# One kernel, 33,926 instructions: the block between the experts and the second attention is merged away, its loads and splits move into the experts, and the side jobs of the second attention take another order

## The chip, the cores and the metric

The kernel runs on one core of a Trainium2 chip. The time is device microseconds of one launch, from the first instruction to the last. Three runs of the kernel before gave 1608.82, 1603.83 and 1608.78 us (median 1608.78). A fourth execution was taken with the hardware profiler and is the source of every row below.

## What is computed

Two layers, each a gated cross-attention and a gated mixture of experts, on 16 sequences of 100 tokens with 256 features, and 16 contexts of 361 rows. All numbers are float32.

```
x = x + tanh(g_xattn[0]) * L0_attention(layernorm(x), ctx, ctx)      # 16 heads of 64
x = x + tanh(g_ffn[0])   * L0_experts(layernorm(x))                  # 8 experts of 1024, gelu, the best 2 of each token
x = x + tanh(g_xattn[1]) * L1_attention(layernorm(x), ctx, ctx, mask) # 16 heads of 16
x = x + tanh(g_ffn[1])   * L1_experts(layernorm(x))                  # 8 experts of 256, silu, the best 2, and a shared one
```

In the second attention `logits = q @ k / sqrt(16) + mask * -1e9`, then a softmax over 361 keys, times the values, times `Wo`, plus `bo`.

## The kernel before

**Precision.** Matrix products are made of float32 split in two parts: `hi` is the value rounded to the engine's fast format, `lo` the rest. A product is three matmuls (`three_pass`, L103 to L105). So each weight and each activation is split before it is used: a cast on ScalarE (ACT) makes `hi`, a subtraction on GpSimd (POOL) or VectorE (DVE) makes `lo`.

**Blocks.** The program is a row of blocks: `prepare`, `attention0`, `experts0`, `close_layer0`, `attention1`, `experts1`. Each block ends with a barrier of all engines. In a block each engine has its own list of instructions in program order, and semaphores tie the lists together. An engine whose next instruction waits does nothing else.

**experts0.** The tokens are sorted by expert into 20 tiles of 256 rows. A tile has 8 steps k = 0 to 7. A step is six matmuls to the hidden layer (`hidden_of`) and, two steps late, six to the output (`output_of`). The weights of tile m+1 are split while tile m is computed: they come in four pieces of 128 x 1024; ACT casts them behind its steps 0, 2, 3 and 5 (`high_of(m + 1, ...)`), POOL subtracts pieces 0, 1 and 3, DVE piece 2. The PE list waits ahead of the first matmul of a tile for the `lo` of pieces 0 and 1. POOL's list is a loop over the tiles *whose weights it subtracts*, ACT's a loop over the tiles *that are computed*; the first is one tile ahead of the second. Each raw piece has two buffers, and SP loads the next piece into one when its `lo` is done. The last tile's rows are stored to DRAM (`moe_y_scratch`), and SP waits for that before the block ends.

**close_layer0.** This block gathers the experts' outputs for batches 0 and 1 with indirect DMAs of POOL (`closing.gather`), adds them to `x` (`add_half`, `add_rest`), takes mean and variance (`new_stats`), the inverse root on POOL (`root`), normalizes (`norm`), turns the rows on the PE and splits the result into `xnormT`. Beside it SP loads the mask, context 0, the four weights and the bias of the second attention (`inputs.load`), ACT and POOL or DVE split them, DVE zeroes `keys_stacked` (128 x 2896, twice), POOL marks a row of ones and ACT fills `queries_stacked` from it, and PE takes the value bias through `Wo`.

**attention1.** A prologue makes keys 0 (job K, two of them), queries (Q, for batches 0 and 1 together), values (V, three), keys 1 and the normalized x of batch 2 (XC). SP stores keys and queries to DRAM and loads them back in another layout (`stack_keys`, `stack_queries`, six DMAs each); the first scores wait for that. Then come 16 batches in pairs, each of 16 head steps h = 0 to 15. A head step is a score matmul, a maximum on DVE, an exponent on ACT, a turn of the probabilities three steps later, and every fourth step the product with the values. Side jobs for other batches stand between the steps, as `side_jobs1` lists them: K makes keys two batches ahead, V values one ahead, XC and XT turn a normalized x, RB spreads the inverse sums, OP is the output projection. They share two PSUM banks in turn (`BANKS`), so each job waits until the job two before it has been read: K, Q, XT and XC by ACT and then DVE, V by ACT, RB and OP by DVE. The raw context has one buffer: SP may load the next one when both splits of the last are done. Both are at h = 12 of each batch (`SPLIT_AT`).

## Time and profile before

| | us |
|---|---|
| runs, median (lowest to highest) | 1608.78 (1603.83 to 1608.82) |
| the profiled execution, its own time | 1607.64 |
| its span, first to last instruction | 1605.9 |
| PE busy in the span | 1408.6 |
| DVE, ACT, POOL busy | 988.0, 902.3, 495.3 |
| mean granted clock of the PE | 0.951 of full |

The span in 40 slices of 40.15 us each: the busy tenths of PE, and the clock that it was granted in tenths of full speed.

```profile
PE   1899999999999999972899999368999999649998
...
PEclk9999999999999999985899999679999999769999
```

Count the slices from 0. Slices 1 to 16 are the first attention, 19 to 24 the experts of layer 0, 27 to 33 the second attention, 36 to 39 the last experts. Where a block ends PE goes low and its clock with it: at 17 and 18, at 25 and 26, at 34 and 35. The dip at 25 and 26 is the place of this change: from the end of the experts at 1011 us to the first scores at 1065. DVE and ACT are less busy than the PE everywhere, but a lower share over a whole stage doesn't say that they are never late in it.

### The profile page before, as it was taken

The page shows a single profiled execution, that of the slowest core. Times are in us where ns is not written, and L with a number is a line of the kernel's source. Part 1 is how long each engine was busy: PE and PEld are TensorE (multiplying, and loading weights), DVE is VectorE, ACT ScalarE, POOL GpSimd, SP SyncE. Part 2 cuts the span into 40 slices and gives each one's busy share as a digit, 9 for nine tenths or more (in the row PEclk, how much of TensorE's full clock was granted, in tenths as well). Part 3 has the DMA queues.
Part 4 walks back from the last instruction along what each step waited for, and adds up shares of the span by engine and source line. Part 5 has one row for each costly group of instructions (what it writes and reads, how often), then busy time and mean ns, then how long its engine had stood idle before and what let it go on. Part 6 is the DMA issues. An engine that isn't in the chain of part 4 may idle for free. (4 is left out here: it accounts for less than half of the span.)

```text
span 1605.9 us, 33926 instructions
## 1 busy us (share of the span) xinstructions
PE 1408.6 (88%) x12036; PEld 1265.0 (79%) x12036; DVE 988.0 (62%) x2337; ACT 902.3 (56%) x2314; POOL 495.3 (31%) x529
## 2 busy tenths in 40 slices
PE   1899999999999999972899999368999999649998
PEld 0678888888888888862799999268888888549997
DVE  5556666666666666663344444347888887566666
ACT  3355555555555555530888888257788888432222
POOL 4112222222222222222656655523333332130000
PEclk9999999999999999985899999679999999769999
DMA  5211111110101011001867663298887876141100
GB/s 164 96 37 37 41 41 42 37 42 30 44 31 44 28 41 42 7 6 31 299 225 245 229 230 123 83 169 151 150 151 150 151 146 113 52 150 42 52 11 21
DMA packets 100331, 151.85 MB, mean 95 GB/s; under 512 B 25942, under 2 KB 86942, under 8 KB 99878
## 3 DMA queue, kind: packets, MB, share of 16 engines
q1 hardware_dynamic: 96070, 143.11, 33.7%
q0 software_dynamic: 4096, 6.57, 1.5%
q8 instruction: 99, 1.62, 0.4%
q14 instruction: 66, 0.54, 0.1%
HBM read 124.24 MB, written 41.91 MB: 103 GB/s over the span
## 5 line engine op out<-in xcount | busy, mean ns | idle before, releaser
L972 ACT ACTIVATE a_probs<-a_ps_scores,a_minus_max 100x361 f32<-100x361 f32 x256 | 143.9, 562 | 186.7 <-DVE a_minus_max L1035 186.7
L1035 DVE TENSOR_REDUCE a_minus_max<-a_ps_scores 100x2 f32<-100x722 f32 x128 | 116.3, 909 | 107.1 <-PE a_ps_scores L850 106.2
L1612 DVE TENSOR_REDUCE a_minus_max<-a_ps_scores 100x1 f32<-100x361 f32 x256 | 133.7, 526 | 52.9 <-PE a_ps_scores L1432 52.3
L1542 ACT ACTIVATE a_probs<-a_ps_scores,a_minus_max 100x361 f32<-100x361 f32 x256 | 147.6, 577 | 31.4 <-DVE a_minus_max L1612 31.0
L1042 DVE COPY a_probsT<-a_ps_probsT 121x600 f32<-121x600 f32 x128 | 100.2, 783 | 94.8 <-PE a_ps_probsT L859 92.7
L859 PE MATMUL a_ps_probsT<-identity,a_probs 100*121 100x100 f32 x768 | 130.9, 280 | 0.9 <-DVE a_probsT L1042 0.8
L103 PE MATMUL a_ps_ring<-a_ctxT_hi,a_wk_hi 128*128 128x362 f32 x320 | 119.7, 374 | 12.1 <-PEq L91 5.4
L859 PEld LDWEIGHTS a_ps_probsT<-identity,a_probs 100*121 100x121 f32 x768 | 106.7, 184 | 25.1 <-issue 17.4
L1441 PE MATMUL a_ps_probsT<-identity,a_probs 100*121 100x100 f32 x768 | 121.2, 266 | 0.8 <-DVE a_probsT L1618 0.5
L1441 PEld LDWEIGHTS a_ps_probsT<-identity,a_probs 100*121 100x121 f32 x768 | 117.5, 187 | 3.8 <-issue 3.3
L103 PE MATMUL a_ps_ring<-a_wv_hi,a_ctxT_hi 128*121 128x512 f32 (+1 forms) x288 | 113.4, 394 | 0.7 <-DVE a_kT_lo L1632 0.3
L2508 ACT ACTIVATE e_hidden<-e_ps_hidden,bias_cols 128x400 f32<-128x400 f32 x72 | 42.8, 595 | 119.6 <-PE e_ps_hidden L105 119.6
L1432 PE MATMUL a_ps_scores<-a_keys_stacked,a_queries_stacked 128*100 128x362 f32 x256 | 96.6, 379 | 11.5 <-ACT a_probs L1542 6.1
L104 PE MATMUL a_ps_ring<-a_ctxT_lo,a_wk_hi 128*128 128x362 f32 x320 | 106.4, 332 | 0.0
L105 PE MATMUL a_ps_ring<-a_ctxT_hi,a_wk_lo 128*128 128x362 f32 x320 | 106.2, 332 | 0.0
L104 PE MATMUL a_ps_ring<-a_wv_lo,a_ctxT_hi 128*121 128x512 f32 (+1 forms) x288 | 102.6, 356 | 0.0
L105 PE MATMUL a_ps_ring<-a_wv_hi,a_ctxT_lo 128*121 128x512 f32 (+1 forms) x288 | 102.3, 355 | 0.0
L984 ACT ACTIVATE a_keys_hi<-a_ps_ring,bias_cols 128x362 fp32r<-128x362 f32 x128 | 71.3, 559 | 49.1 <-PE a_ps_ring L105 49.1
L2090 POOL TENSOR_TENSOR e_w_0lo<-e_w_raw,e_w_0hi 128x1024 fp32r<-128x1024 f32 x30 | 72.7, 2423 | 53.9 <-ACT e_w_0hi L2102 53.9
L936 POOL TENSOR_TENSOR a_oT_lo<-a_o_flat,a_oT_hi 128x400 fp32r<-128x400 f32 x32 | 33.6, 1051 | 179.1 <-ACT a_oT_hi L1016 179.1
L2090 POOL TENSOR_TENSOR e_w_1lo<-e_w_raw,e_w_1hi 128x1024 fp32r<-128x1024 f32 x30 | 72.0, 2400 | 46.0 <-ACT e_w_1hi L2102 46.0
L874 PEld LDWEIGHTS a_ps_o<-a_probsT,a_values 121*64 121x64 f32 x1536 | 69.1, 139 | 16.1 <-issue 16.1
(379 smaller groups left out, 4587.3 us busy)
## 6 DMA issues: line engine op xcount, KB each, us to landing
e_w_raw<-in_moe_w_dram SPq DMA_DIRECT2D x80, 512.0 KB, 6.6
a_keys_stacked<-keys_scratch SPq DMA_DIRECT2D x96, 181.0 KB
moe_x_scratch<-in_ctxT_dram SPq DMA_DIRECT2D x16, 1008.0 KB
a_ctx_raw<-in_ctxT_dram SPq DMA_DIRECT2D x33, 361.0 KB, 6.5
e_gate<-gates_scratch SPq DMA_DIRECT2D x4, 1600.0 KB, 6.8
keys_scratch<-a_kT_hi SPq DMA_DIRECT2D x16, 362.0 KB, 8.1
keys_scratch<-a_kT_lo SPq DMA_DIRECT2D x16, 362.0 KB, 9.0
e_x_rows<-moe_x_scratch SPq DMA_DIRECT2D x20, 256.0 KB, 2.8
```

Source lines behind the costliest of these rows:

```text
L103: pe.matmul(out, left[0], right[0], start=first, stop=False)
L104: pe.matmul(out, left[0], right[1], start=False, stop=False)
L105: return pe.matmul(out, left[1], right[0], start=False, stop=last)
L859: ins = pe.transpose(t_ps[h % 2][0:KR, k * S:(k + 1) * S], probs[h % 4][:, k * KR:(k + 1) * KR], t.ident[0:S, 0:S])
L972: act.activation(probs[h % 4][:, 0:SC], s_ps[h % 2][0:S, 0:SC], ACT.Exp, bias=minus_max[:, h % 4:h % 4 + 1], accum_out=row_sum[:, local, h ...
L1035: dve.tensor_reduce(minus_max[:, h % 4:h % 4 + 2], s_both[0:S, :, 0:SC], AX.X, ALU.max, negate=True).then_inc(neg_max, 1)
L1042: dve.tensor_copy(pT[h // 2 % 2][:], t_both[0:KR, :, 0:KT * S].rearrange("k a (t s) -> k a t s", s=S))\
L1432: pe.matmul(s_ps[score_bank(local, h)][0:S, 0:CM], qx[local][:, h // GROUPS, h % GROUPS, :], kx[local][:, h % GROUPS, :], start=True, stop ...
L1441: ins = pe.transpose(t_ps[h % 2][0:KR, k * S:(k + 1) * S], probs[h % 4][:, k * KR:(k + 1) * KR], t.ident[0:S, 0:S])
L1542: act.activation(probs[h % 4][:, 0:SC], s_ps[score_bank(local, h)][0:S, 0:SC], ACT.Exp, bias=minus_max[:, h % 4:h % 4 + 1], accum_out=row_ ...
L1612: dve.tensor_reduce(minus_max[:, h % 4:h % 4 + 1], s_ps[score_bank(local, h)][0:S, 0:SC], AX.X, ALU.max, negate=True).then_inc(neg_max, 1)
L2090: pool.tensor_tensor(to[1], raw[m % 2][i][:], to[0].bitcast(F32), ALU.subtract)\
```

## The change

**The closing block goes.** `close_layer0` is removed. The two gathers for batches 0 and 1 now stand at the end of POOL's list in `experts0`, behind waits for the stores of both y buffers. Adding, statistics, root and norm of batches 0 and 1 stand in the prologue of `attention1`, which now is K0, XC0, XC1, Q, V, K1, XC2; the two Q jobs wait for XC1. The mask's split, the marked row, the fills of the queries (now two fills ahead of the first K read on ACT, two behind V), the zero column of the values, the value bias through `Wo` and the load and split of `Wo` are in that prologue too. Only the unused rows of `keys_stacked` are zeroed, by four DMAs of 14 partitions from a small zero tile.

**Loads and splits move into experts0.** SP issues context 0, `wk`, `wq`, `wv` and the bias behind the loads of the first three tiles. ACT splits context 0 behind step 6 of tile 5, `wk` behind step 6 of tile 6, `wq` of tile 7, `wv` of tile 8. DVE subtracts `wq` behind step 6 of tile 8. POOL subtracts context 0 behind its pieces of tile 5, `wk` behind those of tile 6, `wv` behind those of tile 8.

```diff
+        NEXT_AT = 5
@@ experts0, sync
             for m in range(3):
                 load(m)
+            inputs.load(sp)
@@ experts0, gpsimd: m is the tile whose weights are subtracted
                     pool.tensor_tensor(to[1], raw[m % 2][i][:], to[0].bitcast(F32), ALU.subtract)\
                         .then_inc(low_pool, 1)
+                if m == NEXT_AT:
+                    inputs.split_context_low(pool)
+                for at, k in ((1, "k"), (3, "v")):
+                    if m == NEXT_AT + at:
+                        inputs.split_low(pool, k, inputs.w_low[k])
+            pool.wait_ge(tile_map.slots_moved, 1)
+            for k in range(2):
+                pool.wait_ge(y_stored[k], 16 * (NT // 2))
+            for b in range(CLOSED_FIRST):
+                closing.gather(pool, b)
@@ experts0, scalar: m is the tile that is computed
                         high_of(m + 1, (0, 2, 3, 5).index(k))
                     if k == 4:
                         x_high_of(m + 1)
+                if k == 6 and m == NEXT_AT:
+                    inputs.split_context_high(act)
+                for at, w in enumerate("kqv", start=1):
+                    if k == 6 and m == NEXT_AT + at:
+                        inputs.split_high(act, w)
@@ experts0, vector
+                if k == 6 and m == NEXT_AT + 3:
+                    inputs.split_low(dve, "q", inputs.w_low["q"])
@@ side_jobs1
-    if h == 5:
+    if h == 7:
+        jobs.append(("RB", prev, ()))
+    if h == 11:
         jobs.append(("XT", older, ()))
-    if h == 6:
-        jobs.append(("RB", prev, ()))
-    if h in (7, 8, 10):
-        jobs.append(("V", nxt, ({7: 0, 8: 1, 10: 2}[h],)))
+    if h in (6, 8, 10):
+        jobs.append(("V", nxt, (h // 2 - 3,)))
@@ attention1
-    prologue = [("K", 0, (c,)) for c in range(DC)] + [("Q", 0, (c, None)) for c in range(DC)]
-    prologue += [("V", 0, (k,)) for k in range(KT)] + [("K", 1, (c,)) for c in range(DC)]
-    prologue += [("XC", b, ()) for b in range(CLOSED_FIRST, CLOSE_AHEAD)]
+    prologue = [("K", 0, (c,)) for c in range(DC)] + [("XC", b, ()) for b in range(CLOSED_FIRST)]
+    prologue += [("Q", 0, (c, None)) for c in range(DC)] + [("V", 0, (k,)) for k in range(KT)]
+    prologue += [("K", 1, (c,)) for c in range(DC)] + [("XC", b, ()) for b in range(CLOSED_FIRST, CLOSE_AHEAD)]
@@ attention1, sync
                 if name == "prologue":
+                    sp.wait_ge(mask_clear, 1)
+                    sp.dma_start(mask[0][:, 0:SC], dram["mask"]).then_inc(mask_in, 16)
                     load_context(1)
-                    stack_masks(0, 0)
+                    inputs.load_weight(sp, "o")
+                    sp.wait_ge(mask_clear, 2)
+                    inputs.fill_keys(sp, zeros, keys_filled)
                     store_keys(name, 0, 0)
...
                     load_context(2 * pair + 3)
                     store_keys(name, pair, 2)
+                    load_context(2 * pair + 4)
                     store_queries(name, pair, 0, pair + 1)
                     stack_masks(pair, 2)
                     stack_keys(pair, 2)
                     stack_queries(pair + 1, 0)
-                    load_context(2 * pair + 4)
                     store_keys(name, pair, 3)
@@ attention1, gpsimd
+            pool.memset(mask[0][:], 0.0).then_inc(mask_clear, 1)
+            pool.memset(zeros[:].bitcast(F32), 0.0).then_inc(mask_clear, 1)
+            assert inputs.mark_rows(pool, one_row, rows_marked) == MARKED
+            for b in range(CLOSED_FIRST):
+                closing.root(pool, b)
...
+            for b in range(CLOSED_FIRST, CLOSE_AHEAD + 1):
+                closing.gather(pool, b)
+            inputs.pad_values(pool, values_padded)
+            inputs.pad_context(pool, 1)
+            inputs.spread_bv(pool)
+            inputs.split_low(pool, "o", w_low["o"])
@@ attention1, scalar
+                    inputs.fill_queries(act, 0, one_row, rows_marked, MARKED, queries_filled)
...
-                    if h == 8 and p is not None:
+                    if h == 9 and p is not None:
                         rb = plan.latest(name, pair, (local, h), "RB")
@@ attention1, gpsimd
-                    if h == 9 and p is not None:
+                    if h == 10 and p is not None:
                         o_low_part(p)
```

**POOL in the experts, from the second piece of tile 5 on.** `e0_w1_1lo` is the `lo` part of the first-layer weights of an odd tile, `e0_w1_0lo` of an even one (tile 6 here), `a1_` names belong to the second attention. Before:

```order
L2090 TENSOR_TENSOR e0_w1_1lo<-e0_w_raw11,e0_w1_1hi 128x1024
L2090 TENSOR_TENSOR e0_w2_1lo<-e0_w_raw13,e0_w2_1hi 128x1024
L2090 TENSOR_TENSOR e0_w1_0lo<-e0_w_raw00,e0_w1_0hi 128x1024
L2090 TENSOR_TENSOR e0_w1_0lo<-e0_w_raw01,e0_w1_0hi 128x1024
L2090 TENSOR_TENSOR e0_w2_0lo<-e0_w_raw03,e0_w2_0hi 128x1024
L2090 TENSOR_TENSOR e0_w1_1lo<-e0_w_raw10,e0_w1_1hi 128x1024
```

Now:

```order
L2196 TENSOR_TENSOR e0_w1_1lo<-e0_w_raw11,e0_w1_1hi 128x1024
L2196 TENSOR_TENSOR e0_w2_1lo<-e0_w_raw13,e0_w2_1hi 128x1024
L549 MEMSET a1_ctxT0_hi 128x2x3
L549 MEMSET a1_ctxT0_lo 128x2x3
L556 TENSOR_TENSOR a1_ctxT0_lo<-a1_ctx_raw,a1_ctxT0_hi 128x2x361
L2196 TENSOR_TENSOR e0_w1_0lo<-e0_w_raw00,e0_w1_0hi 128x1024
L2196 TENSOR_TENSOR e0_w1_0lo<-e0_w_raw01,e0_w1_0hi 128x1024
L2196 TENSOR_TENSOR e0_w2_0lo<-e0_w_raw03,e0_w2_0hi 128x1024
L567 TENSOR_TENSOR a1_wk_lo<-a1_raw_wk,a1_wk_hi 128x512
```

The subtraction of context 0 stands between the pieces of tile 5 and those of tile 6, and that of `wk` between tile 6 and tile 7.

**ACT in the experts, step 5 to step 0 of the next tile.** `e0_w2_0hi` is the `hi` of the last piece of tile 6, the two ACTIVATEs with `hidden2` are step 6 of tile 5, those with `hidden3` step 7. Before:

```order
L2120 ACTIVATE e0_hidden1hi<-e0_ps_hidden0,e0_b1_cols1 128x256
L2121 ACTIVATE e0_ps_hidden0<-e0_ps_hidden0,e0_b1_cols1 128x256
L2102 CAST e0_w2_0hi<-e0_w_raw03 128x1024
L2120 ACTIVATE e0_hidden2hi<-e0_ps_hidden1,e0_b1_cols1 128x256
L2121 ACTIVATE e0_ps_hidden1<-e0_ps_hidden1,e0_b1_cols1 128x256
L2120 ACTIVATE e0_hidden3hi<-e0_ps_hidden2,e0_b1_cols1 128x256
L2121 ACTIVATE e0_ps_hidden2<-e0_ps_hidden2,e0_b1_cols1 128x256
```

Now:

```order
L2236 ACTIVATE e0_hidden1hi<-e0_ps_hidden0,e0_b1_cols1 128x256
L2237 ACTIVATE e0_ps_hidden0<-e0_ps_hidden0,e0_b1_cols1 128x256
L2218 CAST e0_w2_0hi<-e0_w_raw03 128x1024
L2236 ACTIVATE e0_hidden2hi<-e0_ps_hidden1,e0_b1_cols1 128x256
L2237 ACTIVATE e0_ps_hidden1<-e0_ps_hidden1,e0_b1_cols1 128x256
L545 CAST a1_ctxT0_hi<-a1_ctx_raw 128x2x361
L2236 ACTIVATE e0_hidden3hi<-e0_ps_hidden2,e0_b1_cols1 128x256
L2237 ACTIVATE e0_ps_hidden2<-e0_ps_hidden2,e0_b1_cols1 128x256
```

The cast of context 0, for which POOL's subtraction of context 0 waits, stands behind step 6 of tile 5 and so behind all the casts of tile 6's weights.

**DVE in the second attention, h = 4 to 8 of a batch in the middle.** `a_minus_max` is the maximum of a head, `a_kT_lo` the read of job K, `xnormT_lo` of XT or XC, `a_o_flat` of RB, `c_xnorm` and `xnorm_rows` are the norms of two other batches. Before:

```order
L1701 TENSOR_SCALAR xnorm_rows<-x_rows,a_mean_var,a_rstd 100x256
L1612 TENSOR_REDUCE a_minus_max<-a_ps_scores 100x1
L1618 COPY a_probsT<-a_ps_probsT 121x300
L1632 SCALAR_TENSOR_TENSOR a_kT_lo<-a_ps_ring,bias_cols,a_kT_hi 128x362
L1612 TENSOR_REDUCE a_minus_max<-a_ps_scores 100x1
L1653 TENSOR_TENSOR xnormT_lo<-a_ps_ring,xnormT_hi 128x2x100
L2243 TENSOR_SCALAR c_xnorm<-x_rows,c_mean_var,c_rstd 100x256
L1612 TENSOR_REDUCE a_minus_max<-a_ps_scores 100x1
L1618 COPY a_probsT<-a_ps_probsT 121x300
L1645 TENSOR_TENSOR a_o_flat<-a_o_and_sums,a_ps_ring 128x400
```

Now:

```order
L1802 TENSOR_SCALAR xnorm_rows<-x_rows,a_mean_var,a_rstd 100x256
L1702 TENSOR_REDUCE a_minus_max<-a_ps_scores 100x1
L1708 COPY a_probsT<-a_ps_probsT 121x300
L1722 SCALAR_TENSOR_TENSOR a_kT_lo<-a_ps_ring,bias_cols,a_kT_hi 128x362
L1702 TENSOR_REDUCE a_minus_max<-a_ps_scores 100x1
L2361 TENSOR_SCALAR c_xnorm<-x_rows,c_mean_var,c_rstd 100x256
L1702 TENSOR_REDUCE a_minus_max<-a_ps_scores 100x1
L1708 COPY a_probsT<-a_ps_probsT 121x300
L1702 TENSOR_REDUCE a_minus_max<-a_ps_scores 100x1
L1735 TENSOR_TENSOR a_o_flat<-a_o_and_sums,a_ps_ring 128x400
L1702 TENSOR_REDUCE a_minus_max<-a_ps_scores 100x1
L1708 COPY a_probsT<-a_ps_probsT 121x300
```

The read of XT has left this place (it stands behind h = 12 now), and the read of RB is one head later.

## Rows read from the trace of the kernel before

**Rows 1.** POOL's timeline: start us, us, instruction [idle before <-releaser].
```profile
1014.87 0.39 POOL L2324 MEMSET c_mask<- 16x362 f32 x1 [16.55 <-POOLq L91]
1019.71 1.01 POOL L2209 DMA_INDIRECT c_y<-moe_y_scratch,token_y_slots  x1 [0.30 <-issue]
1037.99 2.33 POOL L532 TENSOR_TENSOR a_wo_lo<-a_raw_wo,a_wo_hi 128x1024 fp32r<-128x1024 f32 x1
```

**Rows 2.** The timeline of PE at the start of the second attention.
```profile
1042.01 0.64 PE L103 MATMUL a_ps_ring<-a_ctxT_hi,a_wk_hi 128*128 128x362 f32 x1 [3.97 <-PEq L91]
1064.62 1.20 PE L1432 MATMUL a_ps_scores<-a_keys_stacked,a_queries_stacked 128*100 128x362 f32 x3 [5.37 <-DMA a_queries_stacked<-queries_scratch]
```

**Rows 3.** The timeline of the DMA queue that SP issues, same place.
```profile
1049.41 0.36 SPq L1331 DMA_DIRECT2D queries_scratch<-a_qT_hi  x1
1051.53 2.69 SPq L1321 DMA_DIRECT2D a_keys_stacked<-keys_scratch  x6
```

**Rows 4.** Timelines of POOL, ACT and DVE, closing block and behind.
```profile
1022.27 1.47 POOL L466 TENSOR_SCALAR_AFFINE_SELECT c_one_row<-c_one_row 128x1 f32<-128x1 f32 x4
1023.78 3.13 ACT L478 CAST a_queries_stacked<-c_one_row 128x800 fp32r<-128x800 f32 x4 [1.13 <-POOL c_one_row L466]
1028.29 0.30 ACT L2261 CAST xnormT_hi<-c_ps 128x200 fp32r<-128x200 f32 x1
1044.20 0.56 ACT L1561 ACTIVATE a_kT_hi<-a_ps_ring,bias_cols 128x362 fp32r<-128x362 f32 x1 [5.80 <-PE a_ps_ring L105]
1022.44 0.48 DVE L2215 SCALAR_TENSOR_TENSOR x_rows<-c_y,token_gates,x_rows 100x256 f32<-100x256 f32 x1 [0.78 <-DMA c_y<-moe_y_scratch,token_y_slots]
1027.16 0.41 DVE L2243 TENSOR_SCALAR c_xnorm<-x_rows,c_mean_var,c_rstd 100x256 f32<-100x256 f32 x1 [2.46 <-POOL c_rstd L2238]
```

**Rows 5.** Timelines of PE, ACT, POOL at two tile borders.
```profile
831.04 0.28 PE L103 MATMUL e_ps_hidden<-e_xT_1hi,e_w_1hi 128*128 128x256 f32 x1
842.92 0.28 PE L103 MATMUL e_ps_hidden<-e_xT_0hi,e_w_0hi 128*128 128x256 f32 x1
841.57 0.45 ACT L2121 ACTIVATE e_ps_hidden<-e_ps_hidden,e_b_cols 128x256 f32<-128x256 f32 x1
836.68 2.41 POOL L2090 TENSOR_TENSOR e_w_0lo<-e_w_raw,e_w_0hi 128x1024 fp32r<-128x1024 f32 x1 [0.43 <-ACT e_w_0hi L2102]
```

**Rows 6.** Experts' window: length, busy PE, PEld, DVE, ACT, POOL, clock, DMA.
```profile
856.00:1000.00 144.00, 144.00 (x1214) 144.00 (x1213) 68.82 (x145) 126.34 (x255) 86.44 (x36) 1.00 0.62 209
```

**Rows 7.** Timelines of ACT and POOL, splits of contexts and weights.
```profile
1048.82 0.79 ACT L1536 CAST a_ctxT_hi<-a_ctx_raw 128x722 fp32r<-128x722 f32 x1
1020.31 0.63 ACT L527 ACTIVATE a_wk_hi<-a_raw_wk 128x512 fp32r<-128x512 f32 x1 [0.67 <-DMA a_raw_wk<-in_L_xattn_Wk_dram]
1051.94 1.70 POOL L1485 TENSOR_TENSOR a_ctxT_lo<-a_ctx_raw,a_ctxT_hi 128x722 fp32r<-128x722 f32 x1
1023.97 2.31 POOL L521 TENSOR_TENSOR a_ctxT_lo<-a_ctx_raw,a_ctxT_hi 128x722 fp32r<-128x722 f32 x1
1036.77 1.26 POOL L532 TENSOR_TENSOR a_wv_lo<-a_raw_wv,a_wv_hi 128x512 fp32r<-128x512 f32 x1
```

**Rows 8.** PE at the second batch's context (timeline); the window behind (columns as rows 6).
```profile
1105.40 0.80 PE L1456 MATMUL a_ps_o<-a_probsT,a_values 121*32 121x100 f32 x24 [3.73 <-ACT a_probsT L1549]
...
1105.40:1109.40 4.00, 4.00 (x38) 3.77 (x39) 2.57 (x6) 2.86 (x10) 0.91 (x1) 0.57 0.77 138
```

**Rows 9.** 1110 to 1390 us: waits (total, times, longest), then a group.
```profile
PE a_ps_ring L1407 <- DVE a_kT_lo L1632: 6.4, 12, 0.6
PE a_ps_ring L1418 <- DVE xnorm_rows L1701: 4.1, 13, 0.7
PE a_ps_o L1456 <- ACT a_probsT L1549: 4.0, 8, 0.8
ACT a_ctxT_hi L1536 <- DMA a_ctx_raw<-in_ctxT_dram: 3.9, 6, 1.2
...
L1653 DVE TENSOR_TENSOR xnormT_lo<-a_ps_ring,xnormT_hi 128x200 fp32r<-128x200 f32 x26 | 9.5, 366 | 5.2 <-ACT xnormT_hi L1572 4.0
```

266 lines of the change are left out of this document (121 added, 145 removed).

## The prediction

> **What bounds the kernel.** I read the 40 slices first. PE is at 9 tenths in almost all slices of the first attention and of the experts, so there any time in which PE stands still is lost. At slices 25 and 26 it is idle for about 50 us, and there the path runs over other engines and DMAs. So I need three things: what the change puts before PE in the experts, how long the path from the experts' last store to the first scores is, and what PE waits for in the second attention.
>
> In the experts, the windows show PE busy for 144.00 of 144 us at clock 1.00 [rows 6]. ACT is busy 126 of these and POOL 86, so both have room on the average. That says nothing yet about order. A tile takes 842.92 - 831.04 = 11.88 us [rows 5].
>
> Between the blocks, POOL resumes at 1014.87 (the closing block), PE at 1042.01 (the attention), and the first scores are at 1064.62, released by the DMA of the queries [rows 1, 2]. From 1110 to 1390 us the waits of PE are short and many [rows 9].
>
> All sums are made against the profiled execution, 1607.6 us, which is 1.1 below the median of the runs.
>
> **Step 1, POOL's order in the experts: +23.8.** POOL's loop counts the tile whose weights it subtracts, ACT's the tile that is computed, one behind. The same NEXT_AT in both is therefore not the same moment. In POOL's list the subtraction of context 0 stands ahead of the pieces of tile 6, but it waits for a cast that ACT makes behind step 6 of tile 5, after all casts of tile 6's weights. Queued behind the waiting instruction are both first-layer pieces of tile 6, for which PE waits at its first matmul. From the rows: step 6's last ACT instruction ends at 841.57 + 0.45 = 842.02, 10.98 us into the tile [rows 5]. Then come the cast 0.79, the subtraction 1.70 [rows 7] and two pieces of 2.41 [rows 5]: 10.98 + 0.79 + 1.70 + 4.82 = 18.29. PE needs them at 11.88, so it waits 6.4, and with some 0.3 for handovers (POOL's start came 0.43 behind its releaser's row [rows 5]) 6.7.
>
> The same happens with `wk` between tiles 6 and 7 and with `wv` between 8 and 9: 10.98 + 0.63 + 1.26 + 4.82 - 11.88 = 5.8, with handovers 6.0 each [rows 5, 7]. `wq` is DVE's, which has no such queue, and costs nothing. Three stalls: 6.7 + 6.0 + 6.0 = 18.7. PE has no slack that could take them up [rows 6].
>
> A stall also costs clock. After PE had waited 3.73 us at 1105.40, it ran the next 4.00 us at a mean granted clock of 0.57, which is partly the lower level, 1.2 GHz: 4.00 x (1 - 0.57) = 1.7 us lost [rows 8]. Three times 1.7 is 5.1. Step 1 is 18.7 + 5.1 = 23.8. From below, it is 0 if PE's wait isn't where I read it (rival A); from above 3 x (7.3 + 2.0) = 28.
>
> The subtraction of a context took 1.70 us at 1051.94, but 2.31 at 1023.97, where DVE subtracted `wq` at the same time [rows 7]. The Trainium skill, in "GPSIMD Engine Reference", section "8. Key points", says that GpSimd and VectorE share SBUF interfaces, so that a DVE instruction in a two-port mode or with two SBUF inputs slows GpSimd down. By that rule the first stall would be 0.6 longer where DVE works with two SBUF inputs beside it, and the sum +24.4. In the experts DVE mostly reads PSUM, so I keep 1.70.
>
> The other additions I cost at nothing: the casts (0.79 and 3 x 0.63) fall into ACT's free 18 of 144 us, though behind step 6, where ACT's next gelu is due one step later; a step is 11.88 / 8 = 1.5 us and its two gelus take 0.9, so a cast of 0.79 makes one step late by some 0.2, if its cover is gone. The loads, about 1.3 MB at most beside 209 GB/s [rows 6], are some 6 us of traffic over 100 us.
>
> **Step 2, the merged block: -14.8.** The barrier before the attention took from POOL's end at 1037.99 + 2.33 = 1040.32 to 1042.01, 1.69 us [rows 1, 2]. So y was stored at about 1014.87 - 1.69 = 1013.2. The four gathers took from 1014.87 + 0.39 to 1019.71 + 1.01, 5.46 us [rows 1]; they now start at once and end at 1018.7, and with the barrier the attention starts at T = 1020.4, 21.6 earlier than before.
>
> Part of this is given back in the prologue. Before, queries were stored 1049.41 - 1042.01 = 7.4 behind the start [rows 2, 3]. Now the first read of K on ACT stands behind two fills, and these behind POOL's marks: memsets (0.39 each, and one more small one) and 1.47, about 2.5, then half of the fills' 3.13, 1.6: 4.1, where that read began 1044.20 - 1042.01 = 2.2 in [rows 4]. That is +2.0. The queries also wait for both XC jobs. For these, DVE adds batch 1 (0.48 twice, then two statistics of like size: 1.7), and each XC is a chain: norm 0.41, PE, cast 0.30 at 1028.29, read 0.37, together 1.8 from 1027.16 on [rows 4, 9]. Twice 1.8 is 3.6. So 7.4 + 2.0 + 1.7 + 3.6 = 14.7.
>
> From there on: the two stores 0.9; the stacking of keys no longer waits for their store (it began 2.1 behind the queries' store, so 1.2 goes); then 1064.62 - 1051.53 = 13.1 to the first scores as before [rows 2, 3], and 0.7 for the mask's two loads, now ahead of the queries'. First scores at 1020.4 + 14.7 + 0.9 + 13.1 + 0.7 = 1049.8, against 1064.62: -14.8. Bounds: if nothing of fills and XC lies on the path, 7.3 less, -22.1; if the marks, fills and both chains stand one behind the other with DVE late by another 3, -11.
>
> **Step 3, contexts: -5.4, -2.5, +1.2.** Context 2p + 4 was loaded behind 12 stacking DMAs, now ahead of the queries' store, some 12 us earlier. The first pair's case made PE idle for 3.73 us and cost 1.7 of clock [rows 8]: -5.4. In later pairs PE waits 4.0 us in total for `a_probsT`, where ACT is held 3.9 us by context loads [rows 9]; I take -2.5, between 0 and -4. The third context now starts about 1 us later relative to the scores: +1.2, between 0 and 3.
>
> **Step 4, order of side jobs: -6.4.** PE waited 6.4 us for the bank that DVE's read of K frees (ahead of RB) and 4.1 for the norm ahead of XT [rows 9]: 10.5 at most. XT leaves the stretch h = 4 to 7, where DVE reads one thing after another, and goes to h = 11, where its norm is long done; RB is a head later. But the banks are two in turn, and V at h = 6 now follows K directly. I take -6 and -0.4 in the last pair. From the other side: XT's cast and read, 0.30 and 0.37 [rows 4, 9], 0.67 a batch, may become late themselves: 0.67 x 15 = +10.
>
> **Sum.** 23.8 - 14.8 - 5.4 - 2.5 + 1.2 - 6.0 - 0.4 = -4.1: 1607.6 - 4.1 = 1603.5, so 1604. A measurement of this kernel tells 0.3%, 4.8 us, from no change; this lies just inside of it.
>
> **Rivals.**
> A: the stalls in the experts don't reach PE, because POOL's pieces aren't what the first matmul waits for last. Against it stands the written order, and that POOL subtracts a piece 0.43 us behind its cast [rows 5]; for it, only that PE waits nowhere today [rows 6]. Then step 1 is 0 and the time 1603.5 - 23.8 = 1580.
> B: the side jobs and contexts give all that PE waits for: 4.5 more in step 4, 1.5 more in step 3, and 2 in the prologue. 1603.5 - 8 = 1596. For it: the waits are all of one kind, of 0.5 us each [rows 9].
> C, slower: XT at h = 11. There ACT casts the next context's raw rows next (0.79, at h = 12) and POOL and ACT split it, so XT's bank is read late and the V or K job two places behind it waits, on PE. It decides from 0.4 us a batch on, where it eats up step 4. At 0.67 a batch it is +10 instead of -6: 1603.5 + 16 = 1620.
>
> **How the numbers follow.** My sum 0.47, A 0.08, B 0.20, C 0.25. The sum's own range is 1597 to 1611, from steps 1 and 2 (-7 and +4, +4). Of the 0.47, about 0.20 lies below 1604.0 (faster by over 0.3% of 1608.8) and 0.25 within, 0.02 above 1613.6. A and B are faster: 0.28, less 0.02. C is 0.22 slower and 0.03 within. Faster 0.46, same 0.30, slower 0.24. The range 1588 to 1619 leaves out A and the upper half of C.
>
> **What the profile after would show.** In the experts, PE idle for 6 to 7 us at the first matmul of tiles 6, 7 and 9, put down to POOL's first-layer `lo`, with a lower clock behind each; tile 8 as before. If those waits are missing, A holds. The time from the last y store to the first scores would be 1049.8 - 1013.2 = 36.6, against 51.4; the prologue's PE would wait for the fills, then for XC's cast and read. In odd batches, ACT would no longer wait for the context's DMA. PE's waits on K's read and XT's norm would shrink from 10.5 to about 4; if new ones for XT's read or for V stand in their place, of over 6 us, C is right. What would make the sum wrong most easily is an experts' wait that runs into the next tile's loads, or a prologue whose chains lie end to end.

## The result, and the profile after

The changed kernel took 1596.32 us (median of 5 runs, 1594.68 to 1597.26), the kernel before on the same chip 1608.78 us (1602.59 to 1609.24). The ratio is 0.9935, with a 95% interval of 0.9914 to 0.9957; the two medians alone would give 0.9923. All of these executions are in the chip's faster state, and only such ones are compared below. The profiled execution has a span of 1595.5 us against 1605.9, so the two traces differ by 10.4 us, and it is these that are compared here.

The slices of the page after, PE's busy tenths and its clock:

```profile
PE   1899999999999999982796899949999999659998
...
PEclk9999999999999999995898999969999999879999
```

Count from 0. Slices 21 and 22 have fallen to 6 and 8, and the clock in 21 to 8: holes in the experts, where PE and its clock stood at 9 before. The dip at 25 and 26 is now in 26 alone, since the experts last longer and the way to the first scores is shorter. Slice 27 is at 9, where it was 8.

**The experts.** PE's timeline at the starts of tiles 6, 7 and 9:

```profile
847.35 0.55 PE L103 MATMUL e_ps_hidden<-e_xT_0hi,e_w_0hi 128*128 128x256 f32 x1 [6.31 <-POOL e_w_0lo L2196]
867.29 0.55 PE L103 MATMUL e_ps_hidden<-e_xT_1hi,e_w_1hi 128*128 128x256 f32 x1 [5.69 <-POOL e_w_1lo L2196]
...
899.66 0.55 PE L103 MATMUL e_ps_hidden<-e_xT_1hi,e_w_1hi 128*128 128x256 f32 x1 [5.97 <-POOL e_w_1lo L2196]
```

Three waits of 6.31, 5.69 and 5.97 us, 18.0 in all, each released by POOL's first-layer `lo`; tile 8 has none. POOL's own timeline says why:

```profile
840.78 1.72 POOL L556 TENSOR_TENSOR a_ctxT_lo<-a_ctx_raw,a_ctxT_hi 128x722 fp32r<-128x722 f32 x1 [10.83 <-ACT a_ctxT_hi L545]
842.47 6.95 POOL L2196 TENSOR_TENSOR e_w_0lo<-e_w_raw,e_w_0hi 128x1024 fp32r<-128x1024 f32 x3
861.17 1.27 POOL L567 TENSOR_TENSOR a_wk_lo<-a_raw_wk,a_wk_hi 128x512 fp32r<-128x512 f32 x1 [11.75 <-ACT a_wk_hi L562]
```

POOL sat idle for 10.83 us until ACT had cast context 0, then did this subtraction, and only then the three pieces of tile 6 in one go. The same holds for `wk` and, at tile 9, for `wv`. The windows of 4 us behind each wait (columns as in [rows 6]) show the clock:

```profile
847.35:851.35 4.00, 4.00 (x19) 4.00 (x20) 0.42 (x1) 1.77 (x3) 2.07 (x1) 0.50 0.84 279
867.29:871.29 4.00, 4.00 (x19) 4.00 (x20) 0.42 (x1) 1.77 (x3) 2.50 (x2) 0.50 0.83 285
899.66:903.66 4.00, 4.00 (x20) 4.00 (x21) 0.42 (x1) 1.77 (x3) 2.52 (x2) 0.53 0.86 294
```

A granted clock of 0.50 is the lower level, 1.2 GHz. It lasted beyond these 4 us: the windows 847.35:852.60, 867.29:872.55 and 899.66:904.60 have mean clocks of 0.54, 0.50 and 0.62, so that 5.25 x 0.46 + 5.26 x 0.50 + 4.94 x 0.38 = 6.9 us were lost in them. From PE's first matmul in the experts to its last it took 1033.50 - 768.19 = 265.3 us, and 1010.70 - 770.52 = 240.2 before: 25.1 more, of which 18.0 are waits and the other 7.1 go to the clock, of which the windows show 6.9.

**Between the blocks.** POOL's first and last gather and its first instruction in the attention, and below it PE at the attention's start, at XC and at the first scores (before: [rows 1, 2]):

```profile
1037.39 1.06 POOL L2327 DMA_INDIRECT c_y<-moe_y_scratch,token_y_slots  x1 [16.27 <-DMA moe_y_scratch<-e_y_rows]
1041.40 1.01 POOL L2327 DMA_INDIRECT c_y<-moe_y_scratch,token_y_slots  x1 [0.30 <-issue]
1045.41 0.39 POOL L1548 MEMSET a_mask<- 16x362 f32 x1 [3.00 <-POOLq L91]
```

Between the last gather and the memset POOL's queue stood in a DRAIN. The view of line 2054, the block's end, gives its duration in ns and its start; it ended at 1038.7 + 5.86 = 1044.56, 2.1 us behind the last gather:

```profile
L2054 POOLq DRAIN  x1: 5862/5862/5862, 1038.7 to 1038.7; - x1
```

```profile
1045.60 0.64 PE L103 MATMUL a_ps_ring<-a_ctxT_hi,a_wk_hi 128*128 128x362 f32 x1 [12.10 <-PEq L91]
1052.55 0.36 PE L1485 MATMUL a_ps_ring<-identity,c_xnorm 100*128 100x100 f32 x2 [3.00 <-DVE c_xnorm L2361]
1076.08 1.20 PE L1494 MATMUL a_ps_scores<-a_keys_stacked,a_queries_stacked 128*100 128x362 f32 x3 [3.49 <-DMA a_queries_stacked<-queries_scratch]
```

From PE's last matmul in the experts to the first scores it took 1076.08 - 1033.50 = 42.6 us, and 1064.62 - 1010.70 = 53.9 before: 11.3 less. SP's queue there, where each row gives the time that SP was held by an issue:

```profile
1047.29 5.51 SPq L480 DMA_DIRECT2D a_keys_stacked<-a_zeros  x4
1052.85 1.83 SPq L1348 DMA_DIRECT2D keys_scratch<-a_kT_hi  x1
1054.73 2.01 SPq L1348 DMA_DIRECT2D keys_scratch<-a_kT_lo  x1
1056.78 1.81 SPq L1404 DMA_DIRECT2D mask_parts_scratch<-a_mask_hi  x1
1059.42 0.38 SPq L1379 DMA_DIRECT2D queries_scratch<-a_qT_hi  x1
```

The four DMAs that zero the keys' unused rows hold SP for 5.51 us. Behind them the stores of keys and mask take 1.8 to 2.0 each, where the same stores took 0.3 to 0.5 before (the other part of the mask took 0.42 here too). SP's waits in this stretch:

```profile
SPq L1369 <- DMA keys_scratch<-a_kT_lo: 0.4, 1, 0.4
SPq L1379 <- DVE a_qT_lo L1728: 0.3, 1, 0.3
```

So the store of the queries at 1059.42 waited for DVE, whose last part of the queries ended at 1058.97 + 0.43 = 1059.40, and not for SP's queue. The stacking of the keys at 1060.79 waited for the landing of the keys' store, which SP had come to only behind the zeroing.

**The second attention.** From the first exponent to the last it took 292.0 us, and 313.0 before: 21.0 less. Pairs of batches take 37.5 us (five in a row at 37.49 to 37.52) instead of 40.2. What PE waits for DVE's read of K and for XT's norm [rows 9] is gone from 1110 to 1340 us; the one wait left there in the list is that of the scores for the exponents, which the kernel before has as well:

```profile
PE a_ps_scores L1494 <- ACT a_probs L1628: 5.5, 7, 0.8
```

The rest, ahead of the experts' first matmul and behind the last exponent, is 2.3 and 0.9 us shorter. The change has next to nothing to do there, and no run explains these 3.2 us; two executions of the kernel before differ by as much (1602.59 and 1609.24). So the ledger of the two traces is -2.3 + 25.1 - 11.3 - 21.0 - 0.9 = -10.4.

### The profile page after: what moved, and what is told of

It is laid out like the page before. It is cut to its first block and busy times, and to the rows that moved or that the text cites. A ratio compares the mean times of both kernels' runs of the same rounds, so it can differ in the third digit from the quotient of the medians.

```text
span 1595.5 us, 33911 instructions
## 1 busy us (share of the span) xinstructions
PE 1410.9 (88%) x12036; PEld 1269.3 (80%) x12036; DVE 979.6 (61%) x2334; ACT 900.4 (56%) x2314; POOL 493.8 (31%) x531
## 5 line engine op out<-in xcount | busy, mean ns | idle before, releaser
L1628 ACT ACTIVATE a_probs<-a_ps_scores,a_minus_max 100x361 f32<-100x361 f32 x256 | 147.9, 578 | 31.4 <-DVE a_minus_max L1702 31.0
L1702 DVE TENSOR_REDUCE a_minus_max<-a_ps_scores 100x1 f32<-100x361 f32 x256 | 134.0, 526 | 37.5 <-PE a_ps_scores L1494 37.2
L103 PE MATMUL a_ps_ring<-a_ctxT_hi,a_wk_hi 128*128 128x362 f32 x320 | 119.8, 374 | 19.7 <-PEq L91 13.5
L103 PE MATMUL a_ps_ring<-a_wv_hi,a_ctxT_hi 128*121 128x512 f32 (+1 forms) x288 | 113.7, 395 | 0.1
L909 PE MATMUL a_ps_o<-a_probsT,a_values 121*64 121x100 f32 x1536 | 81.1, 255 | 0.0
```

Source lines behind the costliest of these rows:

```text
L103: pe.matmul(out, left[0], right[0], start=first, stop=False)
L1628: act.activation(probs[h % 4][:, 0:SC], s_ps[score_bank(local, h)][0:S, 0:SC], ACT.Exp, bias=minus_max[:, h % 4:h % 4 + 1], accum_out=row_ ...
L1702: dve.tensor_reduce(minus_max[:, h % 4:h % 4 + 1], s_ps[score_bank(local, h)][0:S, 0:SC], AX.X, ALU.max, negate=True).then_inc(neg_max, 1)
```

## Experiments

Each time is a median, with the ratio to the kernel before on the same chip and its 95% interval. The experiments ran on several chips, so a difference between two of them goes by ratios where it matters. The traces are of one execution each.

**1. POOL's splits one turn later.** On the changed kernel:

```diff
-                if m == NEXT_AT:
+                if m == NEXT_AT + 1:
                     inputs.split_context_low(pool)
-                for at, k in ((1, "k"), (3, "v")):
+                for at, k in ((2, "k"), (4, "v")):
```

> The changed kernel with POOL's subtractions of context 0, wk and wv one turn of its loop later, so behind the pieces of tiles 6, 7 and 9, when ACT's casts are long done. Theory (POOL's order makes the stalls): the three waits of PE of 6.3, 5.7 and 6.0 us at the starts of tiles 6, 7 and 9 go, with the clock lost behind each; from PE's first to its last matmul in the experts it takes 240 us as in the kernel before, not 265, and the time is 1596.3 - 25 = 1571. Rival (the added casts on ACT, or the added loads, are themselves too much for these tiles): a part of the waits stays, released by an ACT cast or a DMA, and the time is between 1578 and 1590.

Measured: 1575.5 us, ratio 0.981 [0.979, 0.983]. All three waits are gone, and the experts take 1009.31 - 769.11 = 240.2 us again. POOL's timeline shows the same subtractions without a wait ahead of them:

```profile
842.43 1.78 POOL L556 TENSOR_TENSOR a_ctxT_lo<-a_ctx_raw,a_ctxT_hi 128x722 fp32r<-128x722 f32 x1
844.35 2.40 POOL L2196 TENSOR_TENSOR e_w_1lo<-e_w_raw,e_w_1hi 128x1024 fp32r<-128x1024 f32 x1
854.24 1.31 POOL L567 TENSOR_TENSOR a_wk_lo<-a_raw_wk,a_wk_hi 128x512 fp32r<-128x512 f32 x1
```

The theory holds: the order alone made the stalls. The casts on ACT, the loads and the subtractions themselves cost the experts nothing. The whole time fell by 20.8 us between the medians, 20.3 by the ratios, where the theory had 25; the uncertainties of the two ratios just cover the difference.

**2 and 3. One edit of the second attention alone, on the kernel before.** The order of side jobs (with the output's split a head later), and the place of the context's load:

```diff
-    if h == 5:
+    if h == 11:
         jobs.append(("XT", older, ()))
-    if h == 6:
+    if h == 7:
         jobs.append(("RB", prev, ()))
-    if h in (7, 8, 10):
+    if h in (6, 8, 10):
```

> The kernel before with only the new order of side jobs in the second attention (XT at h = 11, RB at 7, V at 6, 8, 10, the output's split one head later). From the first exponent to the last the changed kernel took 292.0 us where the kernel before took 313.0. Theory (the order of the jobs makes most of these 21 us): 14 us less, pairs of 38.2 to 38.6 us instead of 40.2, time 1595. Rival 1 (as in the prediction's sum, the order gives about 6 and the contexts the rest): 1602, pairs of 39.4. Rival 2 (XT in the later stretch costs what it saves): 1608 or more.

```diff
+                    load_context(2 * pair + 4)
                     store_queries(name, pair, 0, pair + 1)
...
-                    load_context(2 * pair + 4)
```

> The kernel before with only the load of context 2p + 4 moved ahead of the queries' store. Theory (the contexts give the first pair's 5.4 us and about 0.3 us in each later pair): 7 us less, time 1602, the wait of ACT for the context's DMA gone in odd batches, pairs of 39.9. Rival (the contexts give most of the 21 us, since a late context holds ACT and then everything behind it): 1595 or less. Rival 2 (the load now collides with the stores of keys and queries): 1609.

Measured: 1598.6 us, ratio 0.9944 [0.9925, 0.9963], for the order; 1597.6 us, ratio 0.9938 [0.9921, 0.9955], for the context. Both lie between their theories and rivals. Behind the first pair, pairs take 38.2 to 39.4 us with the order, and 39.5 with the context, but for one of 40.3 and the last of 38.7. From the first exponent to the last it takes 304.2 and 306.2 us, 8.8 and 6.8 less than before. The waits explain it. With the order alone, the waits of [rows 9] for K and XT are gone, but this stands in the same stretch:

```profile
ACT a_ctxT_hi L1536 <- DMA a_ctx_raw<-in_ctxT_dram: 10.6, 6, 2.4
...
PE a_ps_o L1456 <- ACT a_probsT L1549: 10.8, 8, 2.3
```

ACT waits 10.6 us for contexts where it waited 3.9 before [rows 9], and PE 10.8 for ACT instead of 4.0. The batches are shorter, the loads come no earlier, so part of the wait for the bank has turned into a wait for the DMA. With the early context alone ACT's wait for contexts is gone from this stretch, and PE's wait for K's bank is still there with 6.4 us.

**4. The changed kernel with the old order of jobs.**

> The changed kernel with the old order of side jobs: XT at h = 5, RB at 6, V at 7, 8 and 10, the output's split one head earlier. Theory (the order of the jobs makes most of the 21 us that the second attention gained, and adds to what the contexts give): 14 us more, time 1610, pairs of 39.5 to 39.9 instead of 37.5. Rival (order and contexts remove the same waits, either suffices): 1600 or less. Rival 2 (as in the prediction's sum): 6 us more, 1602.

Measured: 1611.1 us, ratio 1.0015 [0.9999, 1.0030], 14.7 more than the changed kernel between the medians and 12.9 by the ratios, pairs of 39.5 but for the first, the last and one of 42.2. The theory holds.

**5 and 6. Half of the order.** XT alone back at h = 5; and RB, V and the output's split back, with XT at 11:

```diff
+    if h == 5:
+        jobs.append(("XT", older, ()))
...
-    if h == 11:
-        jobs.append(("XT", older, ()))
```

> The changed kernel with XT alone back at h = 5 (RB stays at 7, V at 6, 8 and 10). With the whole old order pairs took 39.5 us, with the new 37.5. Theory (XT's read of 0.37 and its norm crowd the stretch h = 2 to 8 on DVE): pairs of 38.9 or more, 10 us or more back, time 1606. Rival (RB and V stood badly, two banks behind K; where XT stands hardly matters): pairs of 38.0 or less, time 1600 or less.

```diff
-    if h == 7:
+    if h == 6:
         jobs.append(("RB", prev, ()))
-    if h in (6, 8, 10):
-        jobs.append(("V", nxt, (h // 2 - 3,)))
+    if h in (7, 8, 10):
+        jobs.append(("V", nxt, ({7: 0, 8: 1, 10: 2}[h],)))
```

> The changed kernel with XT at h = 11, but RB back at 6, V at 7, 8 and 10 and the output's split one head earlier. Theory (XT crowds DVE): pairs of 38.0 or less, time 1600 or less. Rival (RB directly behind K waits for K's bank, whatever XT does): PE waits for DVE's read of K 0.5 us a batch as before, pairs of 38.6 or more, time 1604 or more.

Measured: 1610.7 us, ratio 1.0012 [0.9996, 1.0028], pairs of 39.6 to 39.7 in the middle, for XT back; 1600.2 us, ratio 0.9954 [0.9938, 0.9971], pairs of 38.2, for RB and V back. XT's place makes most of the gain, some 2 us a pair; RB and V are worth 0.7. In experiment 5 the theory's size holds. In experiment 6 the pairs lie just above the theory's 38.0 and below the rival's 38.6, and the rival's wait of PE for K's bank isn't there. The waits with XT back:

```profile
PE a_ps_ring L103 <- DVE a_kT_lo L1722: 6.3, 12, 0.6
PE a_ps_ring L1480 <- DVE xnorm_rows L1802: 5.0, 14, 1.2
```

The wait for K's read is the same 6 us as before, only that it is now V's matmuls (L103) that wait, not RB's. So it isn't RB that stood badly: with two banks in turn, the job two behind K gets K's bank, whichever it is. PE's timeline in the kernel before, from K's last matmul on, and DVE's read of K:

```profile
1213.34 0.32 PE L105 MATMUL a_ps_ring<-a_ctxT_hi,a_wk_lo 128*128 128x362 f32 x1
1214.52 0.36 PE L1418 MATMUL a_ps_ring<-identity,xnorm_rows 100*128 100x100 f32 x2 [0.40 <-DVE xnorm_rows L1701]
1215.88 0.56 PE L1407 MATMUL a_ps_ring<-identity,a_inverse_wide 100*128 100x100 f32 x4 [0.53 <-DVE a_kT_lo L1632]
...
1215.23 0.59 DVE L1632 SCALAR_TENSOR_TENSOR a_kT_lo<-a_ps_ring,bias_cols,a_kT_hi 128x362 fp32r<-128x362 f32 x1
```

And in the changed kernel at the same place:

```profile
1213.81 0.32 PE L105 MATMUL a_ps_ring<-a_ctxT_hi,a_wk_lo 128*128 128x362 f32 x1
1214.85 0.36 PE L103 MATMUL a_ps_ring<-a_wv_hi,a_ctxT_hi 128*121 128x256 f32 x1
1216.34 0.56 PE L1467 MATMUL a_ps_ring<-identity,a_inverse_wide 100*128 100x100 f32 x4
...
1215.69 0.59 DVE L1722 SCALAR_TENSOR_TENSOR a_kT_lo<-a_ps_ring,bias_cols,a_kT_hi 128x362 fp32r<-128x362 f32 x1
```

The bank comes free no sooner than before: DVE's read of K ends 2.5 us behind the start of K's last matmul in both kernels (1215.82 - 1213.34, 1216.28 - 1213.81), and RB starts right behind it in both. So DVE's crowding, which the theories of experiments 5 and 6 gave as the reason, isn't what changed. What differs is what PE has to do in these 2.5 us. Before, it had XT's two matmuls and two head steps, and stood idle for 0.40 us until XT's norm came and for 0.53 until the bank was free. Now it has V's six matmuls, whose data is ready, and one more head step, and the profile shows no idle time. Such waits come to 10.5 us in seven pairs [rows 9], 1.5 a pair, most of what XT's place is worth.

**7, 8 and 9. The prologue, on the kernel of experiment 1.** First the fills behind both reads of K on ACT and the statistics of batch 1 ahead of them on DVE; then, on top, the gathers of batches 0 and 1 at the start of the attention's block, with keys 0 stored ahead of the zeroing; then the zeroing ahead of all stores, while SP is idle:

```diff
-                    inputs.fill_queries(act, 0, one_row, rows_marked, MARKED, queries_filled)
+                        if j.kind == "XC" and j.batch == 0:
+                            inputs.fill_queries(act, 0, one_row, rows_marked, MARKED, queries_filled)
...
-                    add_new(0)
+                    for b in range(CLOSED_FIRST):
+                        add_new(b)
...
```

> On e1_pool_later (1575.5): in the prologue ACT fills the queries behind both reads of K instead of ahead of them, and DVE adds and takes the statistics of batch 1 ahead of the first read of K instead of behind it. From the attention's first matmul to the first scores it took 30.5 us in the changed kernel. Theory (the way from batch 1's statistics over norm, XC and Q to the queries' store sets the first scores): 3 us less, 27.5, time 1572.5. Rival (SP's queue sets it: the keys' rows are zeroed there for 5.5 us and the stores stand behind that): 1 us less at most, time 1575.

```diff
@@ attention1, sync
+                    store_keys(name, 0, 0)
                     sp.wait_ge(mask_clear, 2)
                     inputs.fill_keys(sp, zeros, keys_filled)
-                    store_keys(name, 0, 0)
@@ experts0, gpsimd
-            for k in range(2):
-                pool.wait_ge(y_stored[k], 16 * (NT // 2))
-            for b in range(CLOSED_FIRST):
-                closing.gather(pool, b)
@@ attention1, gpsimd
             pool.memset(mask[0][:], 0.0).then_inc(mask_clear, 1)
+            for b in range(CLOSED_FIRST):
+                closing.gather(pool, b)
```

> On e7_prologue: the four gathers of batches 0 and 1 move from the end of the experts' block to the start of POOL's list in the attention's, and SP stores keys 0 ahead of zeroing the unused rows. In the changed kernel it took 12.1 us from PE's last matmul in the experts to its first in the attention (store of y to its landing 3.9, gathers 5.0, barriers 3.2). Theory (gathers and barriers lie end to end, and keys 0 can be made during the gathers): the attention starts 5 us earlier, the statistics come at the same time or 1 us earlier, and the first scores 2 to 4 us earlier than in e7_prologue: time 1569. Rival (the first scores hang on the statistics alone, which wait for the gathers wherever these stand, and the gathers now start behind the barriers): no change or 2 us more, 1572 to 1575.

```diff
@@ attention1, sync
-                    store_keys(name, 0, 0)
                     sp.wait_ge(mask_clear, 2)
                     inputs.fill_keys(sp, zeros, keys_filled)
+                    store_keys(name, 0, 0)
@@ attention1, gpsimd
             pool.memset(mask[0][:], 0.0).then_inc(mask_clear, 1)
+            pool.memset(zeros[:].bitcast(F32), 0.0).then_inc(mask_clear, 1)
             for b in range(CLOSED_FIRST):
                 closing.gather(pool, b)
-            pool.memset(zeros[:].bitcast(F32), 0.0).then_inc(mask_clear, 1)
```

> On e8_gathers (1572.4): POOL zeroes the small tile ahead of the gathers, and SP zeroes the unused rows of the keys while it has nothing else (in e8_gathers it was idle for 10 us there), ahead of the store of keys 0. In e8_gathers DVE had the queries ready at 1032.1, but SP reached their store at 1034.1, behind 5.0 us of zeroing and 4.2 us for the mask's two stores. Theory (SP's list in program order sets the first scores): the store of the queries comes 2 us earlier, within 24.5 us of PE's last matmul in the experts instead of 26.2, and the first scores 2 to 4 us earlier, 38 to 40 us behind it instead of 41.7; time 1569. Rival (the DMA engines, not SP's list, set it: all of this traffic has to pass ahead of the scores): the store comes earlier, the scores not, time 1572. Rival 2 (the zeroing collides with the gathers): the sums come later, 1574.

Measured: 1572.6 us (ratio 0.979 [0.976, 0.982]), 1572.4 us (0.978 [0.975, 0.982]) and 1574.6 us (0.980 [0.978, 0.981]). By time none of the three can be told from experiment 1. The traces say more. In experiment 7 the norms came 1.3 us earlier, but the queries' store and the first scores did not (14.1 and 31.4 us behind the attention's first matmul; 14.2 and 31.1 in experiment 1): its theory falls. DVE had the queries 12.7 us behind that matmul and SP came to them 1.4 later; the stacking of the keys began 16.7 us behind it in both kernels, when the keys' store had landed, which SP issues behind the zeroing. One of SP's waits there, in experiment 7:

```profile
SPq L1369 <- DMA keys_scratch<-a_kT_lo: 1.7, 1, 1.7
```

So SP's queue was what held, as the rival said, through the store of the keys more than through that of the queries. In experiment 8 the attention starts 4.2 us behind the experts instead of 12.1, and the first scores come 41.4 us behind PE's last matmul (which ended at 1008.24) instead of 43.2 in experiment 1 and 43.4 in 7, 2.0 less, at the low end of its theory:

```profile
1012.44 0.64 PE L103 MATMUL a_ps_ring<-a_ctxT_hi,a_wk_hi 128*128 128x362 f32 x1 [4.20 <-PEq L91]
1049.65 1.20 PE L1494 MATMUL a_ps_scores<-a_keys_stacked,a_queries_stacked 128*100 128x362 f32 x3 [7.30 <-DMA a_queries_stacked<-queries_scratch]
```

DVE's first sum and its last part of the queries, and SP's rows there:

```profile
1019.60 0.48 DVE L2330 SCALAR_TENSOR_TENSOR x_rows<-c_y,token_gates,x_rows 100x256 f32<-100x256 f32 x1 [10.57 <-DMA c_y<-moe_y_scratch,token_y_slots]
1031.63 0.43 DVE L1731 SCALAR_TENSOR_TENSOR a_qT_lo<-a_ps_ring,bq_scaled,a_qT_hi 128x200 fp32r<-128x200 f32 x1 [0.85 <-ACT a_qT_hi L1653]
```

```profile
1024.78 5.02 SPq L480 DMA_DIRECT2D a_keys_stacked<-a_zeros  x4
1031.24 2.84 SPq L1404 DMA_DIRECT2D mask_parts_scratch<-a_mask_lo  x1
1034.12 0.42 SPq L1379 DMA_DIRECT2D queries_scratch<-a_qT_hi  x1
```

DVE has the queries at 1031.63 + 0.43 = 1032.1, and SP comes to them at 1034.12, behind the zeroing (5.02) and a store of the mask that held it for 2.84. Experiment 9 took this away and failed by its second rival. DVE's first sum and SP's rows:

```profile
1024.77 0.48 DVE L2330 SCALAR_TENSOR_TENSOR x_rows<-c_y,token_gates,x_rows 100x256 f32<-100x256 f32 x1 [14.41 <-DMA c_y<-moe_y_scratch,token_y_slots]
```

```profile
1015.41 5.73 SPq L480 DMA_DIRECT2D a_keys_stacked<-a_zeros  x4
1037.88 0.38 SPq L1379 DMA_DIRECT2D queries_scratch<-a_qT_hi  x1
```

The first sum, which waits for two gathers, came 15.2 us behind PE's last matmul (which ended at 1009.56) instead of 11.4. POOL issued the gathers as early as before; they shared the DMA engines with the zeroing. The first scores came 43.4 us behind, 2.0 later than in experiment 8. The Trainium skill, in "DMA: Bandwidth & Descriptors", section "Queues, rings and completion order", says that each DMA engine serves the queues that have work for it in turn, so a transfer of POOL's queue isn't kept from SP's traffic by being in another queue. This run agrees: the sum came 3.8 us later.

**10. The changed kernel with the context's load in its old place.**

> The changed kernel with the load of context 2p + 4 back behind the stacking. The order of jobs alone gave 9 us on the kernel before, the context alone 10, both 21 in the second attention. Theory (each of the two waits hides part of the other: with the faster order ACT waited 10.6 us for contexts instead of 3.5): 11 to 13 us more than the changed kernel, 1608, pairs of 39.0 to 39.4, ACT waiting for the context's DMA in most odd batches for 2 us. Rival (the two gains add, and the missing 2 us are noise): 8 to 9 us more, 1605, pairs of 38.2.

Measured: 1609.1 us, ratio 1.0008 [0.9997, 1.0019], 12.8 more than the changed kernel between the medians and 11.7 by the ratios. The waits from 1110 to 1390 us:

```profile
ACT a_ctxT_hi L1622 <- DMA a_ctx_raw<-in_ctxT_dram: 15.0, 7, 3.5
...
PE a_ps_o L1518 <- ACT a_probsT L1635: 13.4, 9, 3.4
```

ACT waits 15.0 us for contexts, PE 13.4 for ACT. Pairs take 38.7 to 41.0 instead of 37.5, but for the last. The theory's time holds; the pairs of the trace, which is of the slowest of the 11 executions, are longer than its 39.0 to 39.4. The faster the loop, the longer ACT waits for a late context.

**11 and 12. Both edits of the second attention alone on the kernel before, and both undone on the changed kernel.**

> The kernel before with both edits of the second attention, the order of side jobs and the early context, and nothing else. Alone they gave 9 and 10 us. Theory (with both, neither wait can take the other's place): more than the sum, 20 to 22 us, time 1587, pairs of 37.5 us. Rival (they add at most): 1589 to 1592, pairs of 38.5.

> The changed kernel with both edits of the second attention undone: what is left of the change is the merged block and the splits in the experts. Theory (25.1 us lost in the experts, 11.3 won between them and the first scores, as the two traces show): 13.8 us slower than the kernel before, 1608 + 14 = 1622. Rival (since taking back the context's place alone cost 12.7 us and the order alone 14.7, the two undone cost at most some 15 together): 1611 to 1613.

Measured: 1585.0 us, ratio 0.9860 [0.9841, 0.9879], pairs of 37.5 but one; 1619.2 us, ratio 1.0074 [1.0055, 1.0094], pairs of 39.9 to 41.5 but the first. Both are nearer to the theory than to the rival. The times side by side:

| second attention | on the kernel before | in the changed kernel |
|---|---|---|
| neither edit | 1608 | 1619.2 |
| order of jobs only | 1598.6 | 1609.1 |
| context only | 1597.6 | 1611.1 |
| both | 1585.0 | 1596.3 |

Each column gains 23 us by both edits. On the kernel before the two singly gain some 9 and 10, in the changed kernel 10 and 8, which leaves 3 to 5 us that come only with both. By the ratios it is 3.5 and 2.3, and either is uncertain by about 5, so the times alone don't show that the gains are more than additive. The traces do point that way. From the first exponent to the last the kernel before gains 8.8 and 6.8 singly and 18.9 with both; the changed kernel 3.0 and 5.1 singly and 21.0 with both, though there the two traces with one edit are of the slowest of 10 and 11 executions. And the waits show how. What ACT waits for contexts from 1110 to 1390 us is 3.9 on the kernel before and 10.6 with the order alone; in the changed kernel it is 7.7 with neither edit and 15.0 with the order alone; with the early context it is gone from all four.

Each row loses about 11 us to the rest of the change; the 13.5 of the third doesn't differ from that by more than the runs are uncertain. Without the stalls the rest of the change is a gain: 1585.0 - 1575.5 = 9.5 us from experiment 11 to experiment 1, 8.2 by the ratios.

## Why the prediction came out as it did

It said 1604, a range of 1588 to 1619, and faster as the likeliest of the three. The kernel is faster by 12.5 us between the medians and 10.4 between the traces, where the sum had 4.1. That the time lies so near the sum is in part luck: steps 1 and 2 came out 1.3 and 3.5 us dearer than summed, the second attention 7.9 cheaper (21.0 instead of 5.4 + 2.5 - 1.2 + 6.4 = 13.1), and 3.2 lie where no step looked. The time is also that of rival B, by luck as well: more came from step 4, as it said, but its 2 us in the prologue had the wrong sign.

**Step 1, right.** Predicted were waits of 6.7, 6.0 and 6.0 us at tiles 6, 7 and 9, and 23.8 in all. Measured were 6.3, 5.7 and 6.0, and 25.1 in all. The 0.3 for handovers wasn't there: with PE waiting, POOL made its three pieces in 6.95 us without a gap. The clock cost 7.1 us instead of 5.1: the rows that I priced it from had 0.57 over 4 us, behind a wait of 3.73 us, and here it was 0.50, 0.50 and 0.53 behind waits of 5.7 to 6.3, and the lower level went on beyond the 4 us that I had counted. Experiment 1 gives the whole 25.1 back between the same two ends of its trace, and 20.8 between the medians (1596.3 to 1575.5), each ratio being uncertain by 0.2%. Rival A has fallen. The subtraction of context 0 took 1.72 us, the 1.70 that I kept, not the 2.31 that it had beside a DVE instruction with two SBUF inputs. By the rule of the Trainium skill, "GPSIMD Engine Reference", section "8. Key points", that longer time needs such an instruction, or one in a two-port mode, on DVE beside it, and DVE's rows show none with two SBUF inputs there. But there was one at the third stall, which I had overlooked when I wrote that `wq` costs nothing:

```profile
893.01 0.68 DVE L570 SCALAR_TENSOR_TENSOR a_wq_lo<-a_raw_wq,a_wq_hi 128x512 fp32r<-128x512 f32 x1
893.26 1.55 POOL L567 TENSOR_TENSOR a_wv_lo<-a_raw_wv,a_wv_hi 128x512 fp32r<-128x512 f32 x1 [10.75 <-ACT a_wv_hi L562]
```

Beside DVE's subtraction of `wq` the one of `wv` took 1.55 us, where it took 1.26 alone [rows 7], and the wait at tile 9 is 0.28 longer than that at tile 7. Here the trace agrees with the rule.

**Step 2, right in kind, too large by 3.5.** It said -14.8, the traces say -11.3. The attention's start came 12.1 us behind PE's last matmul, not 9.7: what went wrong is the barrier of 1.69. That row was of a block end behind which POOL had just computed; behind POOL's gathers the same step took 1045.60 - 1042.41 = 3.2, of which 2.1 are the drain on POOL's queue. Where the gathers stand behind the block's end instead, in experiment 8, the attention starts 4.2 us behind PE's last matmul. And y was stored later than the 1013.2 of the text, since the first barrier is shorter than the second: the gathers began 3.9 us behind PE's last matmul, where I had 2.5. From the attention's start to the queries' store it took 13.8, where I had 14.7; this part ended with DVE's read of the queries, as summed, with SP's queue, which I had left out, 0.3 us short of holding it. From there to the scores it took 16.7 instead of 14.7. I had let the wait for the keys' store go (the 1.2) and counted the zeroing of the keys' rows at nothing. But the zeroing held SP for 5.5 us, the keys were stored behind it, and their stacking waited for the landing of that store and began 1.4 us behind the queries' store, where I had 0.9. The rest of the 2.0 lies between the start of the stacking and the scores: 15.3 us against 13.1 before and the 0.7 for the mask. The DMA engines moved 168 GB/s there instead of 142, so more traffic shared them, but no run separates what that cost.

**Step 3, the sum right, its terms not.** -5.4 - 2.5 + 1.2 = -6.7. Alone, the context gave 6.8 us from the first exponent to the last (313.0 to 306.2). But the first two pairs took only 3.4 us less, where I had 5.4, and the others 3.4, where I had 1.3 net. The wait of 3.73 us itself is gone in experiment 3 (0.2 is left of PE's waits for `a_probsT` there). Between the medians of whole times experiment 3 gave 9.9 us.

**Step 4, mis-sized.** It said -6.4. Alone the order gave 8.8 us in the loop (313.0 to 304.2), and beside the early context 22.6 - 9.9 = 12.7 by experiments 3 and 11, or 12.9 to 14.7 by experiment 4. Two sentences of it failed. "10.5 at most" took PE's waits in a stretch of 280 us as an upper bound; that is 7 pairs of 8, and 1.5 us a pair, but the pairs lost 2.0. And "but the banks are two in turn" led me to halve it: I counted V directly behind K as a new risk, when V's six matmuls fill the time in which K's bank is read and XT's two did not. Both waits of [rows 9] went altogether, where I had kept some 4 of their 10.5 us.

**What the sum lacked.** All terms of steps 3 and 4 were added, as if each wait could be removed on its own. The context's wait grows when the loop gets faster (3.9 to 10.6 us on ACT), and the order's gain is held back by it. What the two edits give beyond their sum is 3.3 us between the traces of the kernel before and 2 to 5 by the times, which are too uncertain to show it. Nothing in the rows of before says this in one number, but it was to be seen: the context's load is tied to DMAs, not to the loop.

**Rival C** has fallen: XT at h = 11 left no wait of PE for V, K or XT from 1110 to 1340 us.
